# Attention, the low halves of the weights: 13 of 36 on GpSimd, other fp32 tiles, values ahead of the score pieces on TensorE

## The edit

Five more low halves of each head (13, not 8) are made by GpSimd, in other slots. The four slots without a split are 1, 12, 19 and 26, not 4, 14, 24 and 34. On TensorE the product with the values stands ahead of the slot's score piece, not behind it. VectorE makes the low half of the slot before (SOON = 1), not of the one two back. The turned output of a group comes one slot later. The ring of the low halves gets a name of its own and keeps its 9 buffers.

```diff
     LAG = 6
+    SOON = 1
     RAW = 10
     RING = 9
+    LOWS = 9
...
-            at = self.ends[u] + self.LAG + 2
+            at = self.ends[u] + self.LAG + 3
...
-        self.split = [i not in (4, 14, 24, 34) for i in range(n)]
-        assert sum(self.split) % self.RING == 0
-        self.low = [None if not x else "P" if i in (1, 6, 11, 17, 21, 26, 30, 37) else "D" for i, x in enumerate(self.split)]
+        self.split = [i not in (1, 12, 19, 26) for i in range(n)]
+        assert sum(self.split) % self.RING == 0 and sum(self.split) % self.LOWS == 0
+        self.low = [None if not x else "P" if i in (3, 8, 11, 14, 18, 23, 24, 27, 29, 31, 32, 33, 37) else "D" for i, x in enumerate(self.split)]
...
+            def low(h, s):
+                _, g, k = plan.slots[s]
+                c = masked_columns(g, k)
+                r = plan.ring(s)
+                high_ready(pool, h, s)
+                before = plan.ring_before(h, s, plan.LOWS)
+                after(pool, pv_done, N * before[0] + before[1] + 1)
+                pool.tensor_tensor(pt_l[plan.ring(s, plan.LOWS)][:, c:], pt[s % plan.RAW][:, c:], wide(pt_h[r][:, c:]),
+                                   ALU.subtract).then_inc(low_p, 1)
...
-                    low(*back(h, s, 2, N))
+                    low(*back(h, s, plan.SOON, N))
...
                     key_scores(h, b, s)
+                    weigh(back(h, s, plan.LAG, N)[0], b if s >= plan.LAG else (b + 2) % 3, back(h, s, plan.LAG, N)[1])
                     for i, (t, x, n, _) in enumerate(items):
                         if t == s:
                             item(h, b, i, x, n, plan.buffer(h, i))
-                    weigh(back(h, s, plan.LAG, N)[0], b if s >= plan.LAG else (b + 2) % 3, back(h, s, plan.LAG, N)[1])
```

More of the change, by code:

```diff
@@ L593, in width, with ring, ring_before @@
         return P * (QG * self.groups[x[1]] + x[2] + 1)
-    def ring(self, s):
-        return sum(self.split[:s]) % self.RING
-    def ring_before(self, h, s):
+    def ring(self, s, size=RING):
+        return sum(self.split[:s]) % size
+    def ring_before(self, h, s, size=RING):
         order = [i for i, x in enumerate(self.split) if x]
-        at = order.index(s) - self.RING
+        at = order.index(s) - size
         return (h, order[at]) if at >= 0 else (h - 1, order[at])
@@ L675, in phase_attention @@
         pt_h = [sb(f"pt_h{k}", [P, HALF], F32R) for k in range(plan.RING)]
-        pt_l = [sb(f"pt_l{k}", [P, HALF], F32R) for k in range(plan.RING)]
+        pt_l = [sb(f"pt_l{k}", [P, HALF], F32R) for k in range(plan.LOWS)]
         ot = [sb(f"ot{k}", [VS, HALF]) for k in range(2)]
@@ L781, in _ @@
             pool.sem_inc(tables_made, 1)
+            def low(h, s):
[7 more added lines that the diff above has]
+                                   ALU.subtract).then_inc(low_p, 1)
             def period(h, _):
                 for s in range(N):
[L785 to L793, removed]
+                    if plan.low[s] == "P":
+                        low(h, s)
             heads(pool, period)
@@ L863, in low @@
                 r = plan.ring(s)
-                before = plan.ring_before(h, s)
+                before = plan.ring_before(h, s, plan.LOWS)
                 high_ready(dve, h, s)
                 after(dve, pv_done, N * before[0] + before[1] + 1)
-                dve.tensor_tensor(pt_l[r][:, c:], pt[s % plan.RAW][:, c:], wide(pt_h[r][:, c:]), ALU.subtract).then_inc(low_d, 1)
+                dve.tensor_tensor(pt_l[plan.ring(s, plan.LOWS)][:, c:], pt[s % plan.RAW][:, c:], wide(pt_h[r][:, c:]), ALU.subtract).then_inc(low_d, 1)
             first = plan.period(-1)
@@ L897, in _ @@
             heads(dve, period)
-            for s in range(N - 2, N):
+            for s in range(N - plan.SOON, N):
                 low(H - 1, s)
@@ L1041, in weigh @@
                     low_ready(pe, h, s)
-                    last = pe.matmul(p_o[u % 2][0:VS, c:], vs[b][:, k, 0:VS], pt_l[r][:, c:], start=False, stop=final)
+                    last = pe.matmul(p_o[u % 2][0:VS, c:], vs[b][:, k, 0:VS], pt_l[plan.ring(s, plan.LOWS)][:, c:], start=False, stop=final)
                 else:
```

## What the kernel has to compute

```python
scores = jnp.einsum('bqhd,bkhd->bhqk', q, k) * SCALE            # 32 heads of 32 channels, S = 2048
scores = jnp.where(causal[None, None], scores + bias[None], -jnp.inf)
attn = jax.nn.softmax(scores, axis=-1)
out = jnp.einsum('bhqk,bkhd->bqhd', attn, v).reshape(B, S, HIDDEN)
return out @ w_proj + b_proj
```

## Where the time went without the edit

| | before |
|---|---|
| median of 3 runs | 2681.55 us |
| lowest, highest | 2680.67, 2682.05 us |
| the profiled execution: its own time | 2683.33 us |
| the profiled execution: span | 2681.6 us |
| granted TensorE clock, mean of the span | 0.969 |
| busy: TensorE, VectorE, ScalarE, GpSimd | 93%, 67%, 50%, 18% of the span |

### Its profile

The page is one execution under the profiler, slowest core; times in us unless marked ns, Lnnn a source line. Parts: engine busy times, 40 slices in busy tenths (PEclk is TensorE's granted clock), DMA queues, the critical chain, the costliest instruction groups (busy, mean ns, idle before and its releaser), DMA issues. The chain is left out here.

```text
span 2681.6 us, 36280 instructions
## 1 busy us (share of the span) xinstructions
PE 2485.9 (93%) x11776; PEld 1694.0 (63%) x11776; DVE 1800.0 (67%) x3106; ACT 1352.6 (50%) x2944; POOL 479.5 (18%) x433
## 2 busy tenths in 40 slices
PE   7699999999689999999999999999999989989999
PEld 5577777777445555555555555555555547877887
DVE  6823222222179999999999999999999953445444
ACT  2211111111148888888888888888888871012110
POOL 5300000000012222222222222222222223212111
PEclk9999999999869999999999999999999999998999
DMA  5434333433432222222222222222222021112000
GB/s 170 159 123 134 122 123 127 131 116 106 131 74 56 54 56 55 56 55 56 54 56 54 56 55 56 55 57 54 57 54 56 18 70 57 42 56 84 32 31 39
DMA packets 70139, 200.82 MB, mean 75 GB/s; under 512 B 10460, under 2 KB 27868, under 8 KB 63708
## 3 DMA queue, kind: packets, MB, share of 16 engines
q1 hardware_dynamic: 62952, 174.90, 23.4%
q0 software_dynamic: 7040, 24.12, 3.0%
HBM read 122.15 MB, written 76.32 MB: 74 GB/s over the span
## 5 line engine op out<-in xcount | busy, mean ns | idle before, releaser
L917 ACT ACTIVATE pt<-p_t 128x512 f32<-128x512 f32 (+3 forms) x1280 | 695.7, 544 | 269.2 <-PE p_t L1023 161.9
L807 DVE TENSOR_REDUCE top<-p_s 128x1 f32<-128x1024 f32 (+7 forms) x768 | 686.7, 905 | 112.2 <-PE p_s L973 83.3
L922 ACT ACTIVATE pt_h<-p_t 128x512 fp32r<-128x512 f32 (+3 forms) x1152 | 632.1, 549 | 0.0
L867 DVE TENSOR_TENSOR pt_l<-pt,pt_h 128x512 fp32r<-128x512 f32 (+3 forms) x896 | 615.7, 704 | 18.4 <-ACT pt_h L922 14.1
L1020 PE MATMUL p_t<-qs,ks 100*128 100x512 f32 (+3 forms) x1280 | 523.4, 410 | 8.7 <-ACT pt_h L922 1.7
L793 POOL TENSOR_TENSOR pt_l<-pt,pt_h 128x512 fp32r<-128x512 f32 (+2 forms) x256 | 303.0, 1184 | 1165.6 <-ACT pt_h L922 1031.0
L973 PE MATMUL p_s<-ks,qs 100*128 100x512 f32 (+3 forms) x1280 | 418.4, 397 | 65.2 <-DVE top L807 40.6
L1040 PE MATMUL p_o<-pt_h,vs 128*65 128x512 f32 (+3 forms) x1152 | 444.0, 386 | 0.0
L1020 PEld LDWEIGHTS p_t<-qs,ks 100*128 100x128 f32 x1280 | 240.6, 188 | 295.2 <-ACT pt_h L922 215.5
L1042 PE MATMUL p_o<-pt_l,vs 128*65 128x512 f32 (+3 forms) x1152 | 417.9, 363 | 0.0
L99 PE MATMUL p_y<-xh,wq_h 128*128 128x512 f32 x768 | 308.8, 402 | 28.5 <-DVE y L511 18.6
(11 more groups left out here) (158 smaller groups left out, 3002.6 us busy)
## 6 DMA issues: line engine op xcount, KB each, us to landing
v_scratch<-v_out SPq DMA_DIRECT2D x32, 784.0 KB, 3.6
vs<-v_scratch SPq DMA_DIRECT2D x32, 784.0 KB
qs<-qh_scratch SPq DMA_DIRECT2D x64, 256.0 KB
ks<-kh_scratch SPq DMA_DIRECT2D x64, 256.0 KB
wq_raw<-in_w_qkv POOLq DMA_DIRECT2D x24, 512.0 KB, 4.3
h_scratch<-w_row SPq DMA_DIRECT2D x16, 512.0 KB, 4.0
qh_scratch<-y_h SPq DMA_DIRECT2D x32, 256.0 KB, 2.8
ql_scratch<-y_l SPq DMA_DIRECT2D x32, 256.0 KB, 3.3
```

What stands on the lines that cost most here:

```text
L807: dve.tensor_reduce(top[:, t, c // CHUNK:c // CHUNK + 1], p_s[buf][:, 0:width], AX_X, ALU.max).then_inc(item_used, 1)
L867: dve.tensor_tensor(pt_l[r][:, c:], pt[s % plan.RAW][:, c:], wide(pt_h[r][:, c:]), ALU.subtract).then_inc(low_d, 1)
L917: act.activation(pt[s % plan.RAW][:, c:], p_t[s % 2][:, c:], ACT.Exp).then_inc(exp_done, 1)
L922: act.activation(pt_h[r][:, c:], p_t[s % 2][:, c:], ACT.Exp).then_inc(high_made, 1)
```

## On the chip

Change in run time: -3.6%.

The new kernel takes 2585.03 us (median of 4 runs, 2581.38 to 2585.96), against 2681.8 us for the kernel before, measured beside it (2680.67 to 2682.36). The ratio is 0.9637, with a 95% interval of 0.962 to 0.9654: 96.8 us less, or 3.0 us for each of the 32 heads.

A forecast was written before the change was run, and what follows sets the result against it. No engine alone was taken to bound the attention, VectorE being the fullest that can be relieved. Its relief of 1.7 to 2.5 us per head, cut by TensorE's work to 1.1, gave 36 us: 2645 us, between 2608 and 2686.

The forecast's parts named there:

- the low half one slot behind: Attention, VectorE and GpSimd: VectorE has nothing to subtract just when GpSimd starts on that slot, keeping collisions from growing as much.
- one 512-column tile less: Tiles without a split: one more 512-column tile among them, counted with five low halves as about 3.2 us off VectorE.
- 0.3 us more for TensorE: TensorE in the attention: about 0.3 us more of fp32 matmul, counted against the gain.
- VectorE is the fullest that can be relieved: Attention: no engine alone bounds it; VectorE is busy 182.3 of 200 us, against 160.4 for ScalarE and 42.2 for GpSimd.
- GpSimd's five more low halves: Attention, per head: with one more unsplit 512-column tile, about 3.2 us off VectorE; GpSimd grows from 9.5 to about 14.6 us.
- The collisions: VectorE's low halves beside GpSimd's: about 3 us per head before; with as many collisions as now, 1.5 us is handed back.
- Fill TensorE's wait for VectorE: TensorE's order in the attention: values ahead of the piece fill this wait, and the next scores reach ScalarE sooner; unsized separately.
- The sum: Attention, per head: VectorE falls by 1.7 to 2.5 us, TensorE keeps part, leaving 1.1 us, 36 us over 32 heads.
- some 40 us: TensorE's own work in a head of about 44.6 us, said to keep part of the gain.

## Afterwards

### Why the prediction was right in its direction and wrong in its size

**The main cause.** The largest single part of the 96.8 us is the new place of the four tiles that are multiplied in fp32 without a split. With those four put back to slots 4, 14, 24 and 34 in the new kernel, and GpSimd still making thirteen low halves (two of them one slot off, as they had to be), it took 2655.6 us and not 2585.0: 71 us. With only eight low halves on GpSimd the places are worth 38 us (2649.1 against 2611.2 us; the eight were not the same ones). The kernel before with nothing but the new places and the new thirteen took 2623.0 us, 59 us less. The other parts cost less when undone alone, 31 us for the low half one slot behind and 26 us for five of GpSimd's thirteen; since the parts act on the same waits, these numbers do not add up to the 96.8. The prediction counted this part of the change as one 512-column tile less of work for VectorE and 0.3 us more for TensorE, and gave the places themselves nothing. This is the step that failed: the places at nothing, where the run with the old ones shows 71 us, about half of it from one collision (slot 26, below).

What the places do can be read slot by slot, as the gap between ScalarE's first exponentials, with thirteen low halves on GpSimd in both kernels: 43.85 us per head with the old places, 41.46 with the new, 2.39 less (over 32 heads 76 us, near the 71 measured). Three things make this up.

- Where the fp32 product lands. It takes TensorE 1.05 us for 512 columns (0.62 for 256) and comes six slots after its tile. The old places put it into slots 10, 20, 30 and 0, and these took 1.8 us more together than in the new kernel. The new places put it into 7, 18, 25 and 32, and there 7, 8, 18, 25 and 32 now take 1.8 us more. The landing costs as much as before.
- What the missing split spares ScalarE, its second exponential. It shortens slots 12 and 19 by 0.25 and 0.39 us. In slot 1, where ScalarE copies an output as well, it makes room for the copy: 0.95 us, not 1.45, of which slot 2 takes 0.15 back. That is 1.0 us per head. The old places gained nothing by it: slots 4, 14, 24 and 34 together took 0.08 us more without a split than slots 4, 14, 24 and 34 of the new kernel do with one.
- Where VectorE comes late. Slot 26 took 2.60 us and takes 1.38. With the new places VectorE has no low half to make for slot 19, and so it begins that of slot 22 before GpSimd begins that of slot 23. With the old places it began just after GpSimd, and took 1.78 us instead of 0.68. This part needs GpSimd at slot 23: with the old places and eight low halves on GpSimd slot 26 took 1.40 us. Slot 35 gives 0.14 us more.

The places changed together with 256 columns, three full tiles and one of 256 without a split against two and two; no run had the one without the other. VectorE's late slots also have more than one cure: slot 24 took 2.18 us in the kernel before, 1.24 with nothing but the new places and the new thirteen, and 1.38 with the old places, GpSimd's old eight and all the rest of the change.

**What bounds the attention.** "VectorE is the fullest that can be relieved" was true and of little use. Its busy time per head fell by 4.1 us, and the head by 3.2, but the two do not go together: with five low halves given back to it VectorE was 93% busy, fuller than the 92% before, and the kernel was still 72 us faster than the one before. The fastest kernel of all, with the score piece ahead of the values again, had it 93% busy too. ScalarE's work per head was 36.1 us in both kernels; its idle time fell from 8.6 to 5.4 us per head, and that is the whole gain. ScalarE idles where scores stand behind something in TensorE's queue: a long fp32 product, or a piece whose buffer VectorE has not freed. In the kernel before the worst place was slot 35, 2.71 us, with ScalarE idle for 2.27 us in one stretch.

**GpSimd's five more low halves.** Counted as 3.2 us of plain work off VectorE per head, together with the one tile more without a split. The plain work did go (3.1 us per head, by the time of each shape alone), but the worth of the five is in one slot: with eight on GpSimd and the rest of the new kernel kept, it took 2611.2 us, 26 us more, and one of forty slots changed, number 35, from 1.08 to 2.00 us. With the old places the five more were worth nothing (2655.6 with thirteen, 2649.1 with eight).

**The collisions.** The prediction had them hand back 1.5 us per head more and hoped only that they would not grow as much. This term had the wrong sign. A full low half on VectorE took 686 ns, where it had taken 826 and takes 680 alone, and its low halves lost 0.7 us per head to collisions, not the 3.0 of before: 2.2 us less, where 0.7 to 1.5 us more was forecast. (With the 3.1 us of plain work the low halves take VectorE 5.3 us less per head. Its busy time fell by 4.1: its other instructions took 0.4 us more, and records that follow each other closely overlap, by 4.6 us per head before and 3.7 after.) The two engines still meet, eight times per head and not six, but in five of the meetings VectorE has started first, and then GpSimd's takes 1.39 us and VectorE's 0.68. That the low half one slot behind helps in this is right. With it two behind again, the low half took 808 ns and the kernel 2616.4 us, 31 us more. But of 1.10 us per head, slot 35 had 1.11; collisions elsewhere were hidden. The part is not independent of the others: with the low halves one behind, the old places with GpSimd's old eight still gave 752 ns, and the new kernel with the score piece ahead of the values again gave 757.

**Values ahead of the score pieces.** "Fill TensorE's wait for VectorE" was wrong for the kernel as it ends up. Once VectorE is on time that wait is short, and the piece behind the values reaches VectorE later: its wait for pieces was 39.6 us in 800 with the piece ahead, and 75.7 with the values ahead. With the piece ahead the kernel took 2574.2 us, 11 us less than the new one, on intervals that overlap by a little. With the low halves two slots back the new order and the output one slot later won 6.6 us together, again on intervals that overlap by a little; the later output was not tried by itself.

**The sum.** 1.1 us per head came from VectorE's relief of 1.7 to 2.5 us cut down by TensorE's own work of "some 40 us". VectorE's relief was 4.1 us of busy time. And work of 40 us in a head of 44.6 leaves TensorE 4.6 us of room, so it gave no reason to keep back part of a relief of 2.5: heads came down to 41.5 us, and to 41.2 in the kernel with the piece ahead. Had the whole relief been counted, 1.7 to 2.5 us per head, the sum would have said 54 to 80 us, still less than the 96.8. The range then ended at 2608 us because nothing in the sum stood for waits that a slot's place makes or spares.

### What to carry to other kernels

In a software pipeline with a fixed order, lay the trace out by slot and look at the slots that take longer than their work; a mean busy share of an engine does not tell what moving its work is worth, and here one slot of forty held all that five moved operations and one slot of lag gave. An operation that is long on one engine may cost the same wherever it lands (1.8 us per head at either set of places here); look for the place where what it spares another engine shortens a slot, above all where that engine has an extra task. Give work to GpSimd in the slots where VectorE reads from PSUM or has already begun its own low half, and count a collision only where someone waits for VectorE next.

### What the runs showed of the hardware

A low half on VectorE (two operands in SBUF) that starts while GpSimd's runs ends 0.54 to 0.65 us after that one: 1.20, 1.41 and 1.78 us, against 0.68 alone. When VectorE's starts first it takes 0.68 us, and GpSimd's takes longer, 1.57 us in one case, against 1.28. VectorE's maximum from PSUM beside GpSimd took 1.22 us, as alone. That this costs the kernel nothing in most slots had not been expected: GpSimd's work rose from 9.5 to 15.6 us per head (300.7 of 800 us) while VectorE's full low halves came back to 686 ns. The granted clock was 1.00 in the attention's stretches before and after, so it has no part in the difference.
